# A state-space layer with a quantised branch on eight cores: prefix B by tokens, and the order of work ahead of the scans

### What is the reference?

```python
xc    = silu(causal_depthwise_conv(xn, taps=4) + conv_b)
delta = softplus(xc @ Wd.T + bd)
Bm, Cm = xc @ Wb.T, xc @ Wc.T                 # 16 states
A     = -exp(log_a)
h     = exp(A * delta_t) * h + delta_t * xc_t * Bm_t   # one step for each token t
y_t   = sum over states of h * Cm_t
attn  = (y * sigmoid(xn @ Wg.T + bg)) @ Wo.T + bo
ffn   = xn @ int4_quantised(kernel) + bias + (xn @ a) @ b
out   = x + attn + ffn
```

### What does the change do?

B and C of the main tokens are projected before u is turned, and B of the prefix by tokens (16 small matmuls), copied to SBUF once; the split of B into three bf16 parts and the pick matrix are gone. fill_b turns a column that is repeated 128 times, in four transposes, in place of one bf16 matmul, and stands ahead of turn_ub in the loop. The last three steps of the quantisation come after u. The first u*B is all on VectorE, read from PSUM; of the second, ScalarE makes two tiles. State 0 runs half by half. The prefix scans take their zero from PSUM. The exp table is loaded right after the softplus. There are 36 warm-up matmuls in place of 27, and two more ahead of the prefix convolution. The main tokens are turned ahead of the low-rank product, and normalised on VectorE ahead of the maximum.

The diff, without its declarations, its host lines and the bodies of start_state and scan, which take the half as an argument now and are otherwise as they were:

```diff
     COLS = TAPS + 3 + STATE
-    WARM_UPS = 27
-    ACT_UB = [n for n in range(1, STATE) if n % 4]
+    WARM_UPS = 36
+    ACT_TILES = [0, 2] + [1 if n % 4 else 0 for n in range(2, STATE)]
...
         conv_ps = lambda c: banks[:, 4 + c]
-        b_prefix_ps = banks[0:PARTS * BROWS, 4]
-        b_rest = banks[0:2 * BROWS, 0]
+        bp_tok_ps = banks[:, 4, 0:TT * STATE].rearrange("p (t n) -> p t n", n=STATE)
+        zero_ps = banks[:, 7, T - 1:T]
...
                     pool.wait_ge(ub_turned, HALVES * (n - TOKS + 1))
-                for tt in range(TT - 1 if n in ACT_UB else TT):
+                for tt in range(TT - ACT_TILES[n]):
                     ins = nc.gpsimd.tensor_scalar(ub_tok_slot(n)[:, tt], u_tok[:, tt], bc_tok[:, tt, n:n + 1], 0.0,
...
                     act.wait_ge(ub_turned, HALVES * (n - TOKS + 1))
-                nc.scalar.activation(ub_tok_slot(n)[:, TT - 1], u_tok[:, TT - 1], ACT.Identity,
-                                     scale=bc_tok[:, TT - 1, n:n + 1]).then_inc(ub_last_ready, 1)
+                for tt in range(TT - ACT_TILES[n], TT):
+                    ins = nc.scalar.activation(ub_tok_slot(n)[:, tt], u_tok[:, tt], ACT.Identity,
+                                               scale=bc_tok[:, tt, n:n + 1])
+                ins.then_inc(ub_last_ready, 1)
...
             nc.scalar.copy(ab_sb[:], ab_ps).then_inc(ab_copied, 1)
-            act.wait_ge(pick_loaded, 16)
-            nc.scalar.copy(pick[:], pick_rows[:]).then_inc(pick_made, 1)
             silu(MAIN, 1)
             nc.scalar.copy(own_tokens(MAIN, 1), xT_ps(MAIN, 1)).then_inc(own_copied, 1)
             silu(MAIN, 0)
-            nc.scalar.activation(table_loaded[:], steps[:, 0, PREFIX, 0:1], ACT.Softplus)
+            nc.scalar.activation(table_loaded[:, 1:2], steps[:, 0, PREFIX, 0:1], ACT.Softplus)
             for c in (PREFIX, MAIN):
                 for h in range(HALVES):
                     softplus(c, h)
+            nc.scalar.activation(table_loaded[:, 2:3], steps[:, 0, PREFIX, 0:1], ACT.Exp)
             act.wait_ge(a_ready, 1)
             state_exps(0, 0)
             state_exps(0, 1)
-            act.wait_ge(u_turned, 1)
             for j in reversed(range(PAIRS)):
+                act.wait_ge(ub_first, 2 * (PAIRS - j))
                 nc.scalar.copy(u_tok[:, 2 * j:2 * j + 2].rearrange("p t d -> p (t d)"), u_tok_ps(j)
                                ).then_inc(u_tok_ready, 1)
             act.wait_ge(u_tok_ready, PAIRS)
             act.wait_ge(bc_ready, 1)
-            for tt in range(TT // 2):
-                ins = nc.scalar.activation(ub_tok_slot(0)[:, tt], u_tok[:, tt], ACT.Identity,
-                                           scale=bc_tok[:, tt, 0:1])
-            ins.then_inc(ub_first_act, 1)
             times_b_last(1)
...
                     gate(1)
-                if n + LEAD in ACT_UB:
+                if n + LEAD < STATE and ACT_TILES[n + LEAD]:
                     times_b_last(n + LEAD)
...
             def top_of_all():
                 dve.wait_ge(max_rows, 1)
                 nc.vector.tensor_reduce(mx[:, 1:2], max_ps, AX.X, ALU.max).then_inc(max_all, 1)
+                nc.vector.memset(zero_ps, 0.0).then_inc(zero_made, 1)
...
                         ins.then_inc(pads_ready, 1)
+                        normalise(MAIN, range(TT // 2, TT))
                         top_of_all()
-                        normalise(MAIN, range(TT // 2, TT))
...
             def times_b_first():
-                dve.wait_ge(u_tok_ready, 1)
                 dve.wait_ge(bc_ready, 1)
-                for tt in range(TT // 2, TT):
-                    ins = nc.vector.tensor_scalar(ub_tok_slot(0)[:, tt], u_tok_ps(1)[:, (tt - TT // 2) * D:
-                                                                                      (tt - TT // 2 + 1) * D],
-                                                  bc_tok[:, tt, 0:1], None, ALU.mult)
-                ins.then_inc(ub_first_dve, 1)
-
-            def scan(n):
+                for j in reversed(range(PAIRS)):
+                    dve.wait_ge(u_turned, PAIRS - j)
+                    for t in range(2):
+                        nc.vector.tensor_scalar(ub_tok_slot(0)[:, 2 * j + t], u_tok_ps(j)[:, t * D:(t + 1) * D],
+                                                bc_tok[:, 2 * j + t, 0:1], None, ALU.mult).then_inc(ub_first, 1)
+
+            def scan(n, h, j=0, parts=1):
...
-            def quantise():
+            def quantise_residual():
...
                                                              op0=ALU.mult, op1=ALU.add))
+
+            def quantise_rest():
                 quant_link_to(nc.vector.tensor_scalar(q_val[:], q_val[:], ROUND, -ROUND, ALU.add, ALU.add))
                 quant_link_to(nc.vector.tensor_scalar(q_val[:], q_val[:], -QMAX - 1.0, QMAX, ALU.max, ALU.min))
                 dve.wait_ge(ab_copied, 1)
...
                 dve.wait_ge(prefix_delta_ready, h + 1)
-                dve.wait_ge(zeros_set, 1)
+                dve.wait_ge(zero_made, 1)
                 nc.vector.tensor_tensor_scan(steps[:, h, PREFIX, 1:T], prefix_delta[:, h, 0:T - 1],
-                                             steps[:, h, PREFIX, 0:1].broadcast_to([P, T - 1]), 0.0,
+                                             zero_ps.broadcast_to([P, T - 1]), 0.0,
                                              ALU.add, ALU.add).then_inc(steps_ready, 1)
...
-            quantise()
+            quantise_residual()
             prefix_steps(0)
             prefix_steps(1)
             main_u(0)
             main_u(1)
-            dve.wait_ge(b_done, 1)
-            nc.vector.tensor_copy(b_parts[:], b_prefix_ps).then_inc(b_high, 1)
-            dve.wait_ge(b_high, 1)
-            nc.vector.tensor_tensor(b_rest, b_prefix_ps[0:2 * BROWS], b_parts[0:2 * BROWS],
-                                    ALU.subtract).then_inc(b_less_high, 1)
-            dve.wait_ge(b_less_high, 1)
-            nc.vector.tensor_copy(b_parts[0:2 * BROWS], b_rest).then_inc(b_middle, 1)
-            dve.wait_ge(b_middle, 1)
-            nc.vector.tensor_tensor(b_parts[0:BROWS], b_rest[0:BROWS], b_parts[0:BROWS],
-                                    ALU.subtract).then_inc(b_ready, 1)
+            quantise_rest()
             dve.wait_ge(bc_done, 1)
             nc.vector.tensor_copy(bc_tok[:, :, 0:STATE], bc_tok_ps[:, :, 0:STATE])
             nc.vector.tensor_scalar(bc_tok[:, :, STATE:BC], bc_tok_ps[:, :, STATE:BC], 0.5, None,
                                     ALU.mult).then_inc(bc_ready, 1)
             times_b_first()
+            dve.wait_ge(bp_done, 1)
+            nc.vector.tensor_copy(bp_tok[:], bp_tok_ps).then_inc(bp_ready, 1)
             dve.wait_ge(rest_loaded, 16 * 3)
-            for n in range(STATE):
-                start_state(n)
-                scan(n)
+            for h in range(HALVES):
+                start_state(0, h)
+                scan(0, h)
+            for n in range(1, STATE):
+                for h in range(HALVES):
+                    start_state(n, h)
+                parts = 1 if n < STATE - 1 else PAIRS
+                for j in range(parts):
+                    for h in range(HALVES):
+                        scan(n, h, j, parts)
...
-            def project_b():
+            def project_bp():
                 pe.wait_ge(xc_ready, HALVES)
-                for h in range(HALVES):
-                    ins = nc.tensor.matmul(b_prefix_ps, WbcT[:, h, 0:PARTS * BROWS], xc[:, PREFIX, h],
-                                           start=(h == 0), stop=(h == HALVES - 1))
-                ins.then_inc(b_done, 1)
+                for tt in range(TT):
+                    for h in range(HALVES):
+                        ins = nc.tensor.matmul(bp_tok_ps[:, tt], xc[:, PREFIX, h, tt * P:(tt + 1) * P],
+                                               WbcT[:, h, 0:STATE], start=(h == 0), stop=(h == HALVES - 1))
+                ins.then_inc(bp_done, 1)
             def fill_b(n):
                 if n >= 1:
                     pe.wait_ge(h0_ready, HALVES * n)
-                nc.tensor.matmul(b_ps, pick[:, n:n + 1].broadcast_to([PARTS * BROWS, P]), b_parts[:],
-                                 start=True, stop=True).then_inc(b_filled, 1)
+                for tt in range(TT):
+                    ins = nc.tensor.transpose(b_ps[:, tt * P:(tt + 1) * P],
+                                              bp_tok[:, tt, n:n + 1].broadcast_to([P, P]), ident[:])
+                ins.then_inc(b_filled, 1)
...
                                                       u[:, MAIN, h, tt * P:(tt + 1) * P], ident[:])
-                ins.then_inc(u_turned, 1)
+                    ins.then_inc(u_turned, 1)
             def turn_ub(n, h):
                 i = HALVES * n + h
                 if n == 0:
-                    pe.wait_ge(ub_first_act, 1)
-                    pe.wait_ge(ub_first_dve, 1)
+                    pe.wait_ge(ub_first, TT)
                 else:
                     pe.wait_ge(ub_tok_ready, n)
```

(66 more changed lines are left out.)

### Where does the old version spend its time?

How to read it: one execution, slowest core, us unless ns; L and a number is a source line. 1 busy time by engine, 2 the same in 40 slices (tenths; PEclk the granted TensorE clock), 3 DMA queues, 4 the chain that set the end, 5 groups by cost and what they waited for, 6 DMA issues and landing times.

```text
span 119.9 us, 2237 instructions; the slowest of 8 cores (115.6 to 119.9 us)
## 1 busy us (share of the span) xinstructions
PE 100.9 (84%) x541; PEld 68.4 (57%) x541; DVE 93.3 (78%) x168; ACT 78.9 (66%) x134; POOL 76.9 (64%) x102
## 2 busy tenths in 40 slices
PE   4993999999908969996988989889887977799891
PEld 1342446434208856454767757677567865687680
DVE  0068764897998097968399999999999999998541
ACT  0047526149466199199999999999999999531000
POOL 2017427821808059949999999999999999930000
PEclk9999599999995555799999999999999999999999
DMA  1898400000000000000000000000000000000005
GB/s 27 220 265 207 128 4 3 0 0 5 3 0 3 0 0 0 0 0 0 5 0 3 0 0 0 5 0 3 0 0 5 3 0 0 0 5 0 0 0 175
DMA packets 3819, 3.21 MB, mean 27 GB/s; under 512 B 976, under 2 KB 3664, under 8 KB 3808
## 3 DMA queue, kind: packets, MB, share of 16 engines
q1 hardware_dynamic: 2656, 2.26, 6.8%
q10 hardware_dynamic: 1152, 0.81, 2.6%
HBM read 2.55 MB, written 0.52 MB: 26 GB/s over the span
## 4 chain that ended last, share of the span: by engine, by line
PE 45%; issue 17%; DVE 16%; ACT 13%; DMA 5%; DVEq 1%; ACTq 1%
DVE hist L641 11%; PE banks L772 7%; PE banks L787 6%; PE banks L828 6%; ACT exps L453 5%; ACT hc_tok L463 5%; DMA cols_sb<-cols 5%; PE banks L875 5%; PE banks L861 4%; PE banks L943 3%; PE banks L850 3%; PE banks L837 2%; PE banks L759 2%; DVE exps L614 2%; PE banks L813 2%
## 5 line engine op out<-in xcount | busy, mean ns | idle before, releaser
L361 POOL TENSOR_TENSOR exps<-exps,u 128x1024 f32<-128x1024 f32 (+1 forms) x18 | 38.1, 2124 | 7.0 <-ACT exps L453 7.0
L641 DVE TENSOR_TENSOR_SCAN hist<-exps,h,banks 128x512 f32<-128x512 f32 (+1 forms) x32 | 38.1, 1233 | 0.1
L453 ACT ACTIVATE exps<-steps,a_col 128x1024 f32<-128x1024 f32 x32 | 36.8, 1259 | 0.0
L463 ACT ACTIVATE hc_tok<-banks,bc_tok 128x256 f32<-128x256 f32 x60 | 25.3, 601 | 3.6 <-PE banks L861 3.6
L614 DVE SCALAR_TENSOR_TENSOR exps<-exps,prefix_counts_sb,banks 128x512 f32<-128x512 f32 x32 | 22.7, 746 | 5.5 <-PE banks L802 4.3
L828 PE MATMUL banks<-ident_sb,ub_tok 128*128 128x128 f32 x128 | 20.5, 294 | 6.4 <-DVE hist L641 5.2
L372 POOL TENSOR_SCALAR ub_tok<-u_tok,bc_tok 128x256 f32<-128x256 f32 x48 | 22.1, 477 | 3.3 <-DVE bc_tok L715 3.3
L828 PEld LDWEIGHTS banks<-ident_sb,ub_tok 128*128 128x128 f32 x128 | 15.6, 151 | 9.6 <-issue 9.6
L875 PE MATMUL banks<-ident_sb,hc_tok 128*128 128x128 f32 x120 | 17.7, 280 | 1.6 <-ACT gate_t L477 0.8
L861 PE MATMUL banks<-ident_sb,hist 128*128 128x128 f32 x128 | 17.1, 273 | 0.2 <-DVE hist L641 0.2
L875 PEld LDWEIGHTS banks<-ident_sb,hc_tok 128*128 128x128 f32 x120 | 12.8, 141 | 7.3 <-issue 7.0
(11 more groups left out here) (104 smaller groups left out, 112.3 us busy)
## 6 DMA issues: line engine op xcount, KB each, us to landing
x_tok<-x ACTq DMA_DIRECT2D x2, 256.0 KB, 7.3
x_tok<-x SPq DMA_DIRECT2D x2, 256.0 KB, 6.0
WdT<-wd_t SPq DMA_DIRECT2D x1, 256.0 KB, 10.8
kern_sb<-kern ACTq DMA_DIRECT2D x1, 256.0 KB, 10.9
bias_sb<-bias SPq DMA_DIRECT2D x1, 256.0 KB, 7.8
WgT<-wg_t SPq DMA_DIRECT2D x1, 256.0 KB, 8.0
WoT<-wo_t SPq DMA_DIRECT2D x1, 256.0 KB, 8.2
out<-xn_tok SPq DMA_DIRECT2D x1, 256.0 KB, 2.2
```

What stands on the lines that cost most here:

```text
L361: nc.gpsimd.tensor_tensor(eu, eu, u[:, PREFIX, halves], ALU.mult).then_inc(eu_ready, halves.stop - halves.start)
L453: nc.scalar.activation(exps[:, n % EXPS, h].rearrange("p c t -> p (c t)"), steps[:, h].rearrange("p c t -> p (c t)"), ACT.Exp, scale=a_col ...
L463: ins = nc.scalar.activation(hc_tok[:, n % 2, tt], hT_ps[:, tt], ACT.Identity, scale=bc_tok[:, tt, STATE + n:STATE + n + 1])
L641: nc.vector.tensor_tensor_scan(hist_slot(n)[:, h, tok], decays(n, h)[:, tok], ub_ps(i)[:, tok], start, ALU.mult, ALU.add).then_inc(scanned, 1)
```

### How fast was the old version?

| what | before |
|---|---|
| median of the runs | 120.88 us |
| the profiled execution's own time | 121.47 us |
| its span, slowest of 8 cores (core 7) | 119.9 us |
| spans of the 8 cores | 115.6 to 119.9 us |
| TensorE busy | 100.9 us, 84% |
| VectorE busy | 93.3 us, 78% |
| ScalarE busy | 78.9 us, 66% |
| GpSimd busy | 76.9 us, 64% |
| VectorE's 32 state scans (L641) | 38.1 us, 1233 ns each |
| VectorE's 32 start products (L614) | 22.7 us, 746 ns each; 5.5 us idle ahead of them, 4.3 us of it released by the fill on TensorE (L802) |
| ScalarE's 32 exps (L453) | 36.8 us |
| GpSimd's 18 products by u (L361) | 38.1 us |
| TensorE's 16 fills of B (L802) | 6.6 us |

### What did the forecast say?

The prediction took VectorE to pace the loop at about 3.9 us a state, unchanged, so the gain comes ahead of it and in the first states: 120.88 - 1.5 - 3.0 = 116.4 us, range 113.6 to 118.9.

### Did it help?

The edit saved 3.9% of the run time.

The changed kernel took 116.2 us (median of 4 runs, 115.68 to 116.36) against 120.84 us before: a ratio of 0.961, 95% interval 0.957 to 0.965. The changed kernel's profiled execution took 116.2 us with a span of 114.7 us (core 0); the profiled execution of before took 121.47 us with a span of 119.9 us (core 7).

What follows compares the result with a forecast made beforehand.

Steps and rivals of the forecast that it cites:

- The early step: Ahead of the first softplus: more warm-ups keep TensorE's clock up, low-rank product behind the turning; at most 2.3 us, counted 1.5.
- The quantisation behind u: Before the loop: last quantisation steps after u make u ready about 2 us earlier, perhaps 2.9 with scans at 1.23 us.
- The projection off the path between the turned u and the first u*B: Before state 0: the 3.46 us projection leaves this path; prefix B's costs about as much but runs beside VectorE's four products.
- The bf16 split leaves the path: Before state 0: the three rounding steps and the bf16 split no longer lie on the path; no separate size given.
- The first states: State 0, the gate and state 3 each come about 3 us earlier; VectorE's 4.3 us fill waits were named for gain.
- The loop: Over states: fill grows to four transposes, about 0.6 us, and fits TensorE's 0.64 us wait for the scan; no effect.
- The forecast way to a slower time: TensorE, idle during quantisation and u*B, drops its clock through the first states, delaying scans: about 124 us; slower 0.07.

### Why was the prediction right in its time, and where its reasons were not?

**The main cause.** The largest part of the gain comes from moving TensorE's projection of B and C of the main tokens into its wait for u. Before, TensorE waited 3.33 us for u, its granted clock fell to the lower of its two levels (1.2 in place of 2.4 GHz), and the turning of u and then the projection took 1.94 and 3.46 us, with VectorE waiting 2.71 us for them. In the changed kernel TensorE idles 0.31 us ahead of u, the two take 1.06 and 1.87 us, and VectorE's wait is gone. With this one move taken back the changed kernel took 119.77 us, which gives up 3.6 of the 4.6 us gained (3.3 us by the ratios to the kernel before). The clock by itself is a good part of this. Filling the wait of the kernel before with idle matmuls, and nothing else, brought state 0 from 14.24 to 11.83 us behind the first softplus, where the whole change brings it to 10.02 us. The time fell from 121.16 to 118.42 us, a ratio of 0.983 (by its interval 0.7 to 3.4 us) beside 0.961 for the whole change. These two runs overlap and do not add up. "TensorE: Matmul & The Clock Gate" in the Trainium skill says, in the section "What's actually happening", that the default state is throttled and that activity releases the throttle; these rows agree, with the granted clock at 0.83 in the stretch of the wait (33 to 37 us) and 0.50 behind it (37 to 43 us).

**The early step (forecast 1.5 us by warm-ups that hold the clock, and by turning the main tokens sooner, with VectorE's convolution as the limit that is left): the size held, its reasons only in part.** Up to the first softplus the slowest core gains 1.4 us. With 27 warm-ups again, and without the two ahead of the prefix convolution, the kernel took 116.47 us, no measurable difference from 116.2 us. The 36 warm-ups save the cores whose tokens come late a fall of the clock (on one of them 3.75 us against 1.96 us for four matmuls of the convolution), and they hold up others: with 27, four cores reached the first softplus at 24.45 to 24.80 us, and with 36 all eight at 26.3 to 27.4 us. From the first silu to the first softplus the time fell from 10.58 to 9.39 us, and it is 9.39 us with 27 warm-ups too, on a core at the full clock: those 1.2 us go with the new order of turning and normalising the main tokens, which no run took back by itself. The limit is not the one that was forecast. VectorE's convolution was the limit before, with ScalarE waiting 4.03 us for it; after, it ends 2.2 us earlier, and ScalarE's last wait ahead of the softplus is for TensorE's half. Before, then after:

```profile
25.60 0.63 ACT L435 ACTIVATE xc<-conv_acc 128x512 f32<-128x512 f32 x1 [4.03 <-DVE conv_acc L596]
```

```profile
25.24 0.69 ACT L421 ACTIVATE xc<-banks,cols_sb 128x512 f32<-128x512 f32 x1 [0.76 <-PE banks L757]
```

**The quantisation behind u (forecast: u ready about 2 us earlier, perhaps 2.9 with shorter scans, and the three last steps off the path): u came earlier, but the steps stayed on the path.** Counted from the first softplus, u was done 7.32 us behind it before and 4.58 us behind it after, 2.7 us earlier. The scans give 1.1 us of it (both together 3.39 us before, 2.33 us after; the forecast's 1.70 us each is the mean of a scan of 2.28 us and one of about 1.1 us). The end of u before:

```profile
34.78 1.26 DVE L695 TENSOR_TENSOR u<-steps,xc 128x512 f32<-128x512 f32 x2
```

The three steps now stand between u and the copies of B and C. Put back whole ahead of the scans, the quantisation cost 2.75 us, but the first u*B came only 0.5 us later: VectorE works almost without a break there, so the order mostly moves its work. It shortens it a little, as the last of the three steps takes 0.75 us where GpSimd is idle and took 1.50 us beside GpSimd's product. The rest came because u was late for TensorE: it idled 1.9 us, its clock fell, and the projection of prefix B took 3.44 us in place of 1.97 us, with VectorE waiting 2.35 us for it. With eight idle matmuls in that gap the kernel with the whole quantisation took 115.9 us, no slower than the changed kernel. That is no clean price of the order, as these matmuls held the clock further on as well: state 0 still came about 0.6 us later than in the changed kernel, counted from the first softplus, and state 3 only 0.2 us later. The step failed by treating TensorE's durations as fixed.

**The projection off the path between the turned u and the first u*B: right, and more than a matter of order.** Put back behind the turning of u, it cost 3.6 us: VectorE waited 1.8 us for it, and TensorE, idle for 2 us ahead of u, ran the projection of prefix B behind it in 3.57 us, for which VectorE waited another 1.2 us. In the changed kernel that projection takes 1.97 us, where the forecast had about 3.46 us, and VectorE does not wait for it.

**The bf16 split leaves the path: not so in the kernel before.** Its four steps ran while TensorE turned u and projected, and VectorE still waited 2.71 us after them, so they cost nothing there. In the kernel before with idle matmuls in TensorE's wait, that wait was 0.29 us, so with the clock held they are close to being the limit. In the changed kernel work in that place does count: 4.92 us of stand-in work on VectorE moved state 0 by 5.1 us.

**The first states (forecast: state 0, the gate and state 3 about 3 us earlier each, besides the early step, with the waits for the fill as a place where the gain must come from): more came, and not from those waits.** Counted from the first softplus, state 0 came 4.2 us earlier, the gate 3.5 us and state 3 3.8 us. The waits for the fill gave none of it: VectorE waited 4.3 us for the fills before and 5.7 us after. Some of the gain is given back between state 1, which comes 6.0 us earlier in the span, and state 2, which comes 5.2 us earlier: there the fill of state 1 took 1.09 us in place of 0.60 us, and the first half of the gate's product, which stands ahead of state 2's fill on TensorE, 3.31 us in place of 2.87 us. The half product before, then after:

```profile
47.49 2.87 PE L837 MATMUL banks<-xn,WgT 128*128 128x512 f32 x4
```

```profile
42.18 3.31 PE L823 MATMUL banks<-xn,WgT 128*128 128x512 f32 x4
```

**The loop (forecast: nothing): right.** From state 3 to the end both take 61.07 us, though the fill went from one matmul to four transposes of 0.60 us together. The first rows of state 3, before and after:

```profile
58.83 0.75 DVE L614 SCALAR_TENSOR_TENSOR exps<-exps,prefix_counts_sb,banks 128x512 f32<-128x512 f32 x1 [2.44 <-PE banks L802]
```

```profile
53.63 0.75 DVE L601 SCALAR_TENSOR_TENSOR exps<-exps,prefix_counts_sb,banks 128x512 f32<-128x512 f32 x1 [2.43 <-PE banks L789]
```

**The forecast way to a slower time** (the clock falls while VectorE finishes its work, and stays down through the first states) happened in its first half: the clock was 0.50 or 0.51 from 37 to 43 us on all eight cores. It had been as low there before, and it rose again, so the kernel did not get slower by it. It is not free, though. In the kernel before with idle matmuls in TensorE's wait, six cores kept the full clock from 33 to 51 us and reached state 3 25.9 us behind the first softplus, as early as the changed kernel's cores (25.5 to 26.3 us); the two that lost it took 27.8 and 28.4 us. What idle matmuls would give the changed kernel itself was not run.

**The sum.** That 116.4 us was forecast and 116.2 us came is in part luck. The profiles of the slowest cores gain 1.4 us early and 3.8 us from there to state 3, where the forecast had 1.5 and 3.0 us. But it counted the 3.0 us from VectorE's path with TensorE's pace as it was, while in the kernel before the clock alone, held by idle matmuls, brought state 0 2.4 us earlier, beside 4.2 us with the whole change. What stays open is how the rest (from the ratio of 0.983 to that of 0.961, about 2.7 us) divides between the early order, the shorter scans, the order of the projection and the missing split.

### What carries over to other kernels?

In these kernels a wait of 1.9 to 3.3 us on TensorE was not only lost time: a projection behind it took 3.4 to 3.6 us in place of 1.9 us. So look for independent small projections to put into the wait, and price a late input by what TensorE does after it. Before crediting a reordering on one engine, fill the other engine's gap with idle work and see whether the gain remains; then read the clock behind the gap too, since idle work can hold it longer than the change does. Warm-ups that suit the core with the latest input can hold up the others; judge them by the slowest core.

### What did the runs show of the hardware that was not expected?

- Sixteen small fp32 matmuls took 1.87 us with 32 columns and 1.86 to 1.97 us with 16 at the full clock, 3.46 and 3.44 us at the lower one: the clock counted and the columns did not.
- A scan on VectorE took longer beside GpSimd when both of its inputs lay in SBUF. Before, the first of the two prefix scans ran beside GpSimd's product by u for 1.2 us and took 2.28 us, and the two together 3.39 us, so the second about 1.1 us; after, with the zero read from PSUM, both ran beside that product and took 2.33 us together. "SBUF — State Buffer" in the Trainium skill says in "Who interferes with whom" that a VectorE instruction with two SBUF inputs contends with a GpSimd instruction that reads SBUF; the rows agree.

```profile
29.53 3.13 POOL L378 TENSOR_TENSOR u<-prefix_delta,xc 128x512 f32<-128x512 f32 x2 [4.70 <-ACT prefix_delta L440]
```

```profile
31.47 2.28 DVE L688 TENSOR_TENSOR_SCAN steps<-prefix_delta,steps 128x511 f32<-128x511 f32 x1
```
